# Second experts stage: token rows are scattered to their queue slots group by group within the third attention

### What is the reference?

```python
def _moe_forward(x, w_g, c_fc, c_proj):            # x is the layernorm of the stream
    xf = x.reshape(N, D)                           # N = 2048, D = 128
    logits = xf @ w_g                              # 8 experts
    topv, topi = jax.lax.top_k(logits, 2)
    ...                                            # probs: softmax over the two chosen
    capacity = int(2 * 1.25 * N / 8)               # 640 slots an expert
    mask = one_hot(swapaxes(topi, 0, 1), 8)        # all first choices, then all second choices
    rank = cumsum(mask.reshape(2 * N, 8), axis=0) - 1
    mask = mask * (rank < capacity)
    ...
    exp_batches = einsum('nec,nd->ecd', sec_mask, xf)
    h = gelu(einsum('ecd,edh->ech', exp_batches, c_fc))
    exp_out = einsum('ech,ehd->ecd', h, c_proj)
    out = einsum('nec,ecd->nd', cb, exp_out)
```

### What does the change do?

In steps of the third attention, as soon as two batches (a group of four tiles) are complete, the group is normalised, routed and ranked, and its rows are sent by indirect DMA to `queue_rows` in DRAM. First choices fill an expert's 640 slots from the front. Second choices fill them from the end, so that no slot depends on later groups. Each row carries its token number in a 129th column. Three of the four groups are handled within the attention, the last one after it. Queues are then loaded with one plain DMA each, and the sorting matmuls of this stage go. The diff, cut:

```diff
+            # Layer.seq, the rotation of the W banks (late: the third attention)
+            at = seq.index(("v", "w", "act")) + 1
+            seq[at:at] = [("tT", "r", "act")]
+            at = seq.index((f"S{half + half * 2 // 3}", "w", "dve"))
+            seq[at:at] = [("lg", "r", "act")]
+            seq += [("rk", "r", "dve")]
...
+    def group(b):
+        r = b // 2
+        return Batch(r // 2, r % 2) if b >= 0 and b % 2 == 0 and r < GROUPS else None
     def peeled(b):
...
+        x.grown, x.ranked = group(b - 2), group(b - 4)
+        x.parts["r"], x.parts_before["r"] = group(b - 3), group(b - 4)
+        x.routed = x.parts["r"]
...
             # VectorE, one step of the third attention
+                if L.late:
+                    if at.ranked:
+                        slots_group(dve, at.ranked)
+                    if at.routed:
+                        normalised(dve, 1, at.routed.idx)
...
+                if L.late:
+                    if at.routed:
+                        pick_group(dve, at.routed.idx)
+                    if at.grown:
+                        spread(dve, 1, at.grown.idx)
...
             # TensorE, the same step
+                if L.late and at.routed:
+                    turn_tokens(pe, at.routed, claim("tT", at))
                 some_rows(1, 0, 3)
...
+                if L.late and at.routed:
+                    gate_logits(pe, at.routed, claim("lg", at))
                 some_rows(1, 2, 3)
...
+                if L.late and at.routed:
+                    rank_group(pe, at.routed, claim("rk", at))
...
             # GpSimd, the end of the same step, and behind the attention
+                if L.late and at.ranked:
+                    dispatch(pool, at.ranked.idx)
+                if L.late and at.grown and at.grown.idx < 3:
+                    rms_powers(pool, 1, at.grown.idx)
...
+            rms_powers(pool, 1, 3)
+            dispatch(pool, 3)
             queues_pool(pool)
...
+        def dispatch(pool, r):
+            pool.wait_ge(placed, 3 + r)
+            pool.wait_ge(cleared, 4 * 16)
+            if r:
+                pool.wait_ge(sent, loads_before + 16 * 4 * CHOICES * r)
+            for n in range(4 * CHOICES):
+                k, t = n // 4, 4 * r + n % 4
+                pool.indirect_dma_start(queue_rows, bass.IndirectOffsetOnAxis(ap=slot_i[:, k * NT + t:k * NT + t + 1], axis=0),
+                                        tokens[:, t, :], None, bounds_check=NE * CAPACITY - 1, oob_is_err=False)\
+                    .then_inc(sent, 16)
...
         def queues_sp(sp):
-            store_rows(sp, 1)
+            sp.wait_ge(sent, loads_before + 16 * CHOICES * NT)
+            for e in range(NE):
+                if e >= len(queue):
+                    sp.wait_ge(E["yT"], 2 * (e - len(queue)) + 2)
+                sp.dma_start(queue[e % len(queue)], queue_rows[CAPACITY * e:CAPACITY * (e + 1)].rearrange(
+                    "(q p) c -> p q c", p=P)).then_inc(queue_in[e % len(queue)], 16)
...
+        def pick_group(dve, r):
+            then = lambda ins: gate_step(dve, ins)
+            tiles = slice(4 * r, 4 * r + 4)
+            cut = lambda T: T[:, tiles, :]
+            dve.wait_ge(A[LAYERS[2].name]["r_act"], 2 * r + 2)
+            first_max(dve, then, cut(logit), cut(s1), cut(pick1), cut(s4))
+            then(dve.scalar_tensor_tensor(cut(gb), cut(pick1), -3e38, cut(logit), ALU.mult, ALU.add))
+            first_max(dve, then, cut(gb), cut(s2), cut(pick2), cut(s4))
+            dve.tensor_copy(by_choice(picks_b)[:, :, tiles, :], by_choice(picks)[:, :, tiles, :]).then_inc(picked, 1)
+            then(dve.tensor_reduce(group_sum[:], by_choice(picks)[:, :, tiles, :].rearrange("p k n e -> p k e n"),
+                                   AX.X, ALU.add))
+            dve.tensor_tensor(run_b[:, r + 1], run_b[:, r], group_sum[:], ALU.add).then_inc(picked, 1)
...
+        def slots_group(dve, x):
+            ...
+            bank = group_bank(dve, x, "rk")
+            ...
+            then(dve.tensor_copy(total[:], firsts))
+            then(dve.tensor_tensor(gc[:, 0:4, :], second, total[:].unsqueeze(1).broadcast_to([P, 4, NE]), ALU.add))
+            ...
+            then(dve.tensor_reduce(slot_f[:, 0:8], taken[:, 0:8, :], AX.X, ALU.add))
+            for k in range(CHOICES):
+                then(dve.tensor_scalar(slot_i[:, k * NT + 4 * r:k * NT + 4 * r + 4], slot_f[:, 4 * k:4 * k + 4],
+                                       float(NOWHERE + k * (CAPACITY - 1)), None, ALU.add))
+            dve.sem_inc(placed, 1)
...
+        def rank_group(pe, x, bank):
+            ...
+            pe.wait_ge(picked, 2 * r + 3)
+            pe.matmul(out, before, group, start=True, stop=False, skip_group_check=True)
+            ...
```

More of the change, by code:

```diff
@@ L252, in program @@
         X = sb("X", [P, NT, D])
-        tokens = sb("tokens", [P, NT, D])
+        tokens = sb("tokens", [P, NT, ROW])
         U2 = sb("U2", [P, NT, D])
@@ L376, in program @@
         flat = lambda T: T[:].rearrange("p e f -> p (e f)")
-        queue = [flat(w13_sb)[:, n * CAPACITY:(n + 1) * CAPACITY].rearrange("p (q c) -> p q c", c=D)
+        queue = [flat(w13_sb)[:, n * QT * ROW:(n + 1) * QT * ROW].rearrange("p (q c) -> p q c", c=ROW)
                  for n in range(4)]
@@ L420, in program @@
         both = {k: sem(f"both_{k}") for k in ("tT", "tT_sb", "lg", "lg_sb", "top", "exp")}
-        M = [dict(both, **{k: sem(f"e{n}_{k}") for k in ("t", "rms", "rr", "gate")}) for n in range(2)]
+        M = [dict(both, **{k: sem(f"e{n}_{k}") for k in ("t", "rms", "rr")}) for n in range(2)]
+        gate_steps, steps_taken = sem("gate_steps"), [0]
         picked, counted, located, at_places, numbered, found, placed, merged, rows_out = [sem(n) for n in (
@@ L974, in step, with group_bank, copy_tokens, copy_logits @@
                         exps(b, p)
+                        if p == 5 and L.late and at.routed:
+                            copy_tokens(act, at.routed)
+                if L.late and at.routed:
+                    copy_logits(act, at.routed)
             run_batches(act, step, L.stacked)
-        def route_act(act, n):
-            s = M[n]
+        def group_bank(eng, x, name):
+            L = LAYERS[2]
+            eng.wait_ge(A[L.name]["r_ready"], x.of(L.fills("r"), L.filled(name)))
+            return W[L.bank[name]]
+        def copy_tokens(act, x):
+            act.activation(tT[0][:], group_bank(act, x, "tT")[:], ACT.Copy).then_inc(A[LAYERS[2].name]["r_act"], 1)
+        def copy_logits(act, x):
+            tiles = slice(4 * x.idx, 4 * x.idx + 4)
+            act.activation(logit[:, tiles, :], group_bank(act, x, "lg")[:, 0:4 * NE].rearrange("p (i e) -> p i e", e=NE),
+                           ACT.Copy).then_inc(A[LAYERS[2].name]["r_act"], 1)
+        def route_act(act):
+            s = M[0]
             for r in range(5):
-                tiles = slice(4 * r, 4 * r + 4)
                 if r < 4:
-                    act.wait_ge(s["tT"], 4 * n + r + 1)
+                    act.wait_ge(s["tT"], r + 1)
                     act.activation(tT[r % 2][:], W[r % 2][:], ACT.Copy).then_inc(s["tT_sb"], 1)
                 if r:
-                    act.wait_ge(s["lg"], 4 * n + r)
+                    act.wait_ge(s["lg"], r)
                     act.activation(logit[:, 4 * r - 4:4 * r, :],
@@ L1266, in step, with spread @@
                     split_biases(dve)
+            if L.late:
+                number_tokens(dve)
             run_batches(dve, step, L.stacked)
             dve.wait_ge(s["d_dve"], B * L.empties("d", "dve"))
+        def spread(dve, n, r):
+            s = M[n]
+            tiles, at = slice(4 * r, 4 * r + 4), RMS_STEPS[n] * r
+            if n == 0:
+                dve.tensor_tensor(TTr[:, tiles, :], U2[:, tiles, :], U2[:, tiles, :], ALU.mult).then_inc(s["rms"], 1)
+                dve.wait_ge(s["rms"], at + 1)
+                dve.tensor_reduce(s1[:, tiles, 0], TTr[:, tiles, :], AX.X, ALU.add).then_inc(s["rms"], 1)
+                dve.wait_ge(s["rms"], at + 2)
+                dve.tensor_scalar(s1[:, tiles, :], s1[:, tiles, :], 1.0 / D, EPS, ALU.mult, ALU.add)\
+                    .then_inc(s["rms"], 1)
+                return
+            dve.wait_ge(A[LAYERS[2].name]["d_dve"], (2 * r + 2) * LAYERS[2].empties("d", "dve"))
+            for t in range(4 * r, 4 * r + 4):
+                dve.bn_stats(tile_stats[:, t, :], X[:, t, :]).then_inc(s["rms"], 1)
+            dve.wait_ge(s["rms"], at + 4)
+            for t in range(4 * r, 4 * r + 4):
+                dve.bn_aggr(tile_mv[:, t, :], tile_stats[:, t, :]).then_inc(s["rms"], 1)
+            dve.wait_ge(s["rms"], at + 8)
+            dve.tensor_scalar(s1[:, tiles, 0], tile_mv[:, tiles, 1], EPS, None, ALU.add).then_inc(s["rms"], 1)
@@ new lines, in normalised @@
+        def normalised(dve, n, r):
+            s = M[n]
+            dve.wait_ge(s["rr"], r + 1)
+            for t in range(4 * r, 4 * r + 4):
+                if n == 0:
```

(145 more changed lines are left out.)

174 lines of the change are left out of this document (58 added, 116 removed).

### What does the profiler show before the change?

The page is one execution under the profiler, slowest core; times in us unless marked ns, Lnnn a source line. Parts: engine busy times, 40 slices in busy tenths (PEclk is TensorE's granted clock), DMA queues, the critical chain, the costliest instruction groups (busy, mean ns, idle before and its releaser), DMA issues.

```text
span 900.5 us, 16440 instructions
## 1 busy us (share of the span) xinstructions
PE 651.0 (72%) x5505; PEld 440.9 (49%) x5506; DVE 512.8 (57%) x1336; ACT 344.2 (38%) x608; POOL 388.2 (43%) x598
## 2 busy tenths in 40 slices
PE   1688898855888898554887823788888866199970
PEld 0466666534666666342444412345555535166640
DVE  4776666715877876466333343788887735601113
ACT  1155445432466556312433310155545541043320
POOL 4255545334444543334777723233322001467771
PEclk9999999975799999855999975599999985589995
DMA  6533223800000000010111235322332001011115
GB/s 196 106 72 64 56 51 80 297 1 1 1 2 2 0 1 1 1 47 19 48 49 46 49 104 134 64 51 54 68 65 45 8 1 47 21 44 43 47 45 153
DMA packets 45952, 49.19 MB, mean 55 GB/s; under 512 B 7956, under 2 KB 38500, under 8 KB 44286
## 3 DMA queue, kind: packets, MB, share of 16 engines
q1 hardware_dynamic: 40766, 38.86, 17.8%
q0 software_dynamic: 5120, 9.46, 4.0%
HBM read 34.39 MB, written 14.42 MB: 54 GB/s over the span
## 4 chain that ended last, share of the span: by engine, by line
PE 49%; DVE 21%; issue 10%; DMA 6%; POOL 6%; ACT 4%; SPq 3%; POOLq 0%; DVEq 0%; ACTq 0%
PE OT L1723 7%; DVE row_max L1188 6%; PE W L1669 6%; PE ST L1952 3%; PE ST L1700 3%; PE ST L1908 3%; PE W L1647 2%; ACT PT L926 2%; PE W L1672 2%; PE OT L1963 2%; PE W L1963 2%; POOL PT L689 1%; PE W L1612 1%; PE ST L1852 1%; DMA k_parts<-k_part 1%
## 5 line engine op out<-in xcount | busy, mean ns | idle before, releaser
L1188 DVE TENSOR_REDUCE row_max<-W 128x4 f32<-128x512 f32 (+1 forms) x320 | 205.3, 684 | 67.7 <-PE W L1672 46.2
L1669 PE MATMUL W<-KS,QS 96*128 96x256 bf16 (+1 forms) x768 | 136.2, 271 | 22.4 <-DVE o_tok L1218 6.9
L926 ACT ACTIVATE PT<-ST,exp_shift 128x768 f32<-128x768 f32 x128 | 110.1, 898 | 48.3 <-PE ST L1702 48.3
L1669 PEld LDWEIGHTS W<-KS,QS 96*128 96x128 bf16 x768 | 72.7, 102 | 65.8 <-issue 14.7
L1723 PE MATMUL OT<-PT,VA 128*32 128x256 f32 (+1 forms) x1536 | 89.3, 350 | 13.8 <-POOL PT L691 7.3
L1700 PE MATMUL ST<-QS,KS 128*128 128x256 bf16 x384 | 85.7, 283 | 7.5 <-DVE QS L1207 5.8
L1672 PE MATMUL W<-const_b 128*128 128x128 bf16 x512 | 86.4, 229 | 0.0
L926 ACT ACTIVATE PT<-ST 128x1024 f32<-128x1024 f32 x64 | 62.9, 1022 | 35.7 <-PE ST L1704 35.5
L1723 PEld LDWEIGHTS OT<-PT,VA 128*32 128x32 f32 x1536 | 40.3, 109 | 50.1 <-POOL PT L691 11.2
L689 POOL TENSOR_SCALAR_AFFINE_SELECT PT<-PT 128x508 f32<-128x508 f32 x64 | 41.3, 645 | 46.2 <-ACT PT L926 46.1
L694 POOL TENSOR_SCALAR_AFFINE_SELECT PT<-PT 128x512 f32<-128x512 f32 x64 | 40.6, 641 | 43.4 <-ACT PT L926 42.3
(11 more groups left out here) (236 smaller groups left out, 1291.1 us busy)
## 6 DMA issues: line engine op xcount, KB each, us to landing
KS<-k_parts SPq DMA_DIRECT2D x96, 128.0 KB, 3.6
w_sb<-block_out SPq DMA_DIRECT2D x16, 256.0 KB, 4.0
k_parts<-k_part SPq DMA_DIRECT2D x96, 32.0 KB, 1.9
ctxT<-in_ctx SPq DMA_DIRECT2D x16, 128.0 KB, 3.2
w_sb<-in_L_ffn_w SPq DMA_DIRECT2D x2, 1024.0 KB, 6.9
cf_sb<-in_L_ffn_c_fc SPq DMA_DIRECT2D x1, 2048.0 KB, 15.4
token_rows<-tokens SPq DMA_DIRECT2D x8, 256.0 KB, 2.3
block_out<-zero_row SPq DMA_DIRECT2D x1, 2048.0 KB, 9.0
```

What stands on the lines that cost most here:

```text
L926: act.activation(PT[p % 4][:, :, 0:L.cols], ST[p % 2][:, :, 0:L.cols], ACT.Exp, bias=exp_shift[:] if L.causal else 0.0, scale=L.scale).the ...
L1188: dve.tensor_reduce(row_max[:, i, h:h + k], bank[:, 0:k * t].rearrange("p (h t) -> p h t", t=t), AX.X, ALU.max).then_inc(s["w_dve"], 1)
L1669: last = pe.matmul(bank[:, j * t:(j + 1) * t], QS[m.par][0:MROW, h // L.per_group, i * P:(i + 1) * P], KS[L.slot(m)][0:MROW, h, 0:t], star ...
```

### How fast was the old version?

| | us |
|---|---|
| median of 3 runs | 901.15 |
| lowest, highest | 897.91, 901.91 |
| profiled execution | 902.34 |
| its span in the trace | 900.5 |
| busy in the span: TensorE, VectorE, ScalarE, GpSimd | 651.0, 512.8, 344.2, 388.2 |
| third attention to the last X, about | 560 to 739.7 |
| last X to the first transpose of a queue | 739.7 to 786.97 |
| queues, to the last transpose back | 786.97 to 874.6 |

### What was predicted before the run?

It took the third attention's step on VectorE and TensorE, then a serial chain up to the first expert, to bound the kernel. Sum: 901 - 7.5 - 3 + 16 + 2 = 908 us, range 892 to 922.

### Did it help?

The edit cost 3.3% of the run time.

The kernel became slower: 930.25 us in the median of 4 runs (929.85 to 930.91) against 901.53 before, a ratio of 1.0327 with a 95% interval of 1.0298 to 1.0356. The forecast was 908 us with a range of 892 to 922. The direction was right, and the time lies outside the range.

The account below looks back on a forecast made before the run.

Parts of the forecast that it names:

- VectorE and TensorE bound the step: Third attention: a 20.5 us step has VectorE busy for 17.27 and TensorE for 18.20; TensorE starts the next waiting for VectorE.
- The added operations are about 7 us a group: Per group about 38 small VectorE operations at 0.18 us, some 7 us, plus near 1 us waiting for GpSimd's power.
- Of three groups, some 16 us fall into steps that are full.: Third attention: added operations at the ends of steps, where TensorE waits for VectorE, mostly lengthen the step, 16 us added.
- About 2 us: Third attention: three new PSUM turns leave gaps in the three-bank rotation and xT takes kk's bank, about 2 us more.
- 7.5 us gained ahead of the queues: Between last X and first queue transpose, 47 us: sorting matmuls and first gathers go, the last group's work remains; 7.5 gained.
- 3 us in the queues: In the queues gathers hardly hold TensorE, busy 37.61 us of 40; some 3 us gained there.
- The rival at 895 us: VectorE's added work fits into 3.2 idle us of each step, only 4 of 18 us remain; chance of faster 0.28.

### Why was the prediction right in direction and wrong in size?

The main cause of the slowdown: routing three of the four token groups inside the third attention made that attention 45.0 us longer (last X at 784.3 instead of 739.3 us), and only 13.6 us came back between the attention and the first queue, and 3.5 in the queues. With no group routed inside, and the bank rotation as before, the attention took its old time again (158.2 us from the end of its first step's row maxima to the last X, against 159.4 before and 204.0 after).

- **VectorE and TensorE bound the step.** Right. With the routing in the middle of the steps and the tokens copied early, VectorE had 18.8 us more work than with the same bank rotation and no routing, TensorE was busy for 14.3 us more, and the attention was 24.4 us longer. Making each group's choices twice there, about 2.5 us of added VectorE operations, lengthened two full steps by 1.95 and 2.61 us and VectorE's way to the last X by 2.45.
- **The added operations are about 7 us a group.** Right: in the attention VectorE is busy for 20.2 us more in the kernel after than in the kernel with no routing inside and the same bank rotation, 6.7 a group.
- **"Of three groups, some 16 us fall into steps that are full."** This step failed. Against the kernel with the same bank rotation and no group routed inside, 39.7 us were paid: 29.9 in the four full steps that hold routing (113.0 us against 83.1), and the rest in the step that ends the attention. The prediction noticed that the operations stand where TensorE waits for VectorE, and still priced them by their busy time and one wait of near 1 us for GpSimd. At the border they are a chain across engines: statistics, power on GpSimd, tokens, keys in one step; logits, choices, ranks on TensorE, slots, keys in the next. VectorE idles 1.1 us for GpSimd and 0.5 for TensorE in it, and TensorE stands still for up to 4.6 us. After such a wait it is granted 0.50 of its clock, the lower of its two levels (1.2 GHz), for the first matmuls of the step: eight that had taken 0.65 us took 1.06. In the 7.2 us in which its clock fell, TensorE had been busy for 0.9. The Trainium skill, "TensorE: Matmul & The Clock Gate", section "What's actually happening", says that the throttled state is the default and activity releases it. These traces agree: over the second part of the attention the granted clock was 0.83, against 0.98 before. Moving the same operations into the middle of the steps took 15.7 us off the attention; copying the turned tokens two exponents earlier took 4.2 off by itself, and both together 15.3. So of the 39.7, about 16 are place. Some 24 are also paid in the middle of the steps: work that VectorE pays nearly in full, as the choices made twice show, with a part of TensorE's own that no run separates.
- **The step that ends the attention was left out of the sum.** The prediction counted full steps alone. The last step (last maxima to last X) also grew by 9.0 us, from 18.1 to 27.0 against the kernel before, because the third group's choices, ranks and slots stand in line ahead of the last output.
- **"About 2 us" for the bank rotation.** Mis-sized: 6.1 us. With the three places in the rotation but empty (one run), each full step took 21.3 us instead of 20.45: the first fill of a step takes the bank that the keys have just filled, and TensorE waits 1.0 us there for VectorE's turn of the keys.
- **7.5 us gained ahead of the queues.** The right mechanism, mis-sized: 13.6, measured from the last X. The third group is ranked earlier than the prediction took it to be: its eight scatters begin at 781.16 us, 3.2 ahead of the last X. But a part of this gain was paid in the step ahead, which grew by 9.0: from the last maxima to the first queue the way fell by only 4.6 us, from 65.7 to 61.1. That GpSimd sends the third group's eight ahead of the last group's power came true: VectorE had its statistics at 786.3 us, and the power began at 791.15.
- **3 us in the queues.** Right: 3.5.
- **The rival at 895 us**, the added work fits into 3.2 idle us of each step. It fell: that idle time is waits within the order of the step, and the choices made twice in its middle lengthened it by nearly their own time.

The idea's other half doesn't pay alone either. With the scatters behind the attention the kernel took 918.24 us, since the first queue begins 68.4 us after the last X instead of 47.7. GpSimd issues 32 scatters there, and each group waits for the landing of the one before, 12.1 us a group. Hiding three groups of them saves 34.3 us of that and costs 45.8 in the attention.

What stays open: how much of the 15.7 us of place is the clock and how much the wait itself. No run held one and changed the other. Two traces give a reading: in the four full steps the same 715 matmuls were busy for 84.3 us with the routing at the borders and for 79.2 with it in the middle, at granted clocks of 0.85 and 0.93, so 5.1 of the 10.7 us gained there are busy time and 5.6 are waits. Open is also whether the early copy gains anything on top of the move: by the length of the attention it does not (188.7 us against 188.4), and the kernel's median is 3.6 us lower (919.52 against 923.11).

### What carries over to other kernels?

Work moved from a serial tail into a pipelined loop was not free here at any place that was tried. The loop kept VectorE busy for 17 of 20 us, and some 20 us of small operations cost 24 in the middle of the steps and 39.7 at their borders. Before moving, follow the loop's chain from the end of one step to the start of the next, add every cross-engine round trip that the new operations put on it, and look for the stretches in which TensorE would stand still, since its granted clock fell to 0.50 behind them. Price also the gaps that new, rarely used places leave in a buffer rotation: here every full step paid 0.8 us for them.

### What did the runs show of the hardware that was not expected?

Small VectorE operations with two SBUF inputs took up to three times as long while GpSimd worked. With the choices in the middle of a step, the timeline of VectorE has:

```profile
679.47 0.42 DVE L1514 TENSOR_TENSOR picks<-picks,const_f 128x32 f32<-128x32 f32 x1
679.93 0.19 DVE L1515 TENSOR_REDUCE gate_s<-picks 128x4 f32<-128x32 f32 x1
680.15 0.49 DVE L1516 TENSOR_TENSOR picks<-gate_s,const_f 128x32 f32<-128x32 f32 x1
680.68 0.59 DVE L1389 SCALAR_TENSOR_TENSOR gate_b<-picks,logit 128x32 f32<-128x32 f32 x1
```

and that of GpSimd in the same microseconds:

```profile
679.45 0.40 POOL L665 CAST k_part<-rest 128x256 bf16<-128x256 f32 x1
679.93 0.67 POOL L667 TENSOR_TENSOR k_part<-rest,k_part 128x256 bf16<-128x256 f32 x1
680.55 0.67 POOL L685 TENSOR_TENSOR rest<-qk_s,parts 128x256 f32<-128x256 f32 x1
```

At the border, with GpSimd idle, each of the three took 0.19 us. The reduction between them, which has one input, kept its 0.19. The Trainium skill, "SBUF — State Buffer", section "Who interferes with whom", says that a VectorE instruction with two SBUF inputs contends with a GpSimd instruction that reads SBUF, and that one with at most one SBUF input, outside the two-port modes, does not. These rows agree. Not every such operation is slowed: one at 681.98, as GpSimd began its next, took 0.19 us. So the middle of a step has a price of its own for such operations, about 1.4 us in this group (the choices took 4.4 us, from 678.90 to 683.35, and 3.0 at the border, from 673.10 to 676.12).
